# Last foreign tile of an eight-core stack: three key products added by GpSimd, the former tile's closing work inside its sums, the first expert products ahead of the last group

**Profile.** How to read it: one execution, slowest core, us unless ns; L and a number is a source line. 1 busy time by engine, 2 the same in 40 slices (tenths; PEclk the granted TensorE clock), 3 DMA queues, 4 the chain that set the end, 5 groups by cost and what they waited for, 6 DMA issues and landing times.

```text
span 493.7 us, 6638 instructions; the slowest of 8 cores (491.0 to 493.7 us)
## 1 busy us (share of the span) xinstructions
PE 461.5 (93%) x1952; PEld 313.7 (64%) x1952; DVE 389.1 (79%) x625; ACT 251.0 (51%) x440; POOL 326.0 (66%) x317
## 2 busy tenths in 40 slices
PE   7898999999999898989999999988999979998896
PEld 5565555656565553567777867766775657776685
DVE  2789878888989899788987787777788886876343
ACT  1544443645444542175555665544545335468896
POOL 2799998989798989025767768683856636675000
PEclk9999999999999999989999999999999979999899
DMA  7730101101010000143233232221212112120001
GB/s 218 236 106 5 40 6 39 42 2 42 1 42 0 1 1 0 47 135 99 88 90 115 67 116 86 78 101 42 70 64 90 66 62 82 56 86 0 1 1 42
DMA packets 15638, 30.45 MB, mean 62 GB/s; under 512 B 3028, under 2 KB 4452, under 8 KB 15348
## 3 DMA queue, kind: packets, MB, share of 16 engines
q1 hardware_dynamic: 15044, 29.72, 18.9%
q10 hardware_dynamic: 432, 0.28, 0.3%
q0 software_dynamic: 128, 0.04, 0.1%
HBM read 29.21 MB, written 0.82 MB: 61 GB/s over the span
## 4 chain that ended last, share of the span: by engine, by line
PE 58%; DVE 21%; issue 8%; POOL 6%; ACT 5%; DMA 1%; DVEq 0%; POOLq 0%; ACTq 0%
PE bank L1265 9%; PE bank L1457 7%; PE bank L1459 6%; PE bank L1458 6%; PE bank L1294 4%; POOL h_lo L691 3%; PE bank L1187 3%; DVE work L2034 2%; DVE work L2041 2%; PE bank L1170 2%; DVE work L2139 2%; DVE prod_b L1779 2%; PE bank L1330 1%; PE bank L1291 1%; PE bank L1650 1%
## 5 line engine op out<-in xcount | busy, mean ns | idle before, releaser
L691 POOL TENSOR_TENSOR h_lo<-work,h_hi 128x512 fp32r<-128x512 f32 x81 | 106.3, 1315 | 92.2 <-ACT h_hi L943 82.3
L1030 ACT ACTIVATE bank<-bank,vec 128x512 f32<-128x512 f32 x72 | 47.2, 657 | 65.9 <-PE bank L1459 65.8
L1457 PE MATMUL bank<-t_hi,w_lo 128*128 128x512 f32 x162 | 71.6, 442 | 1.0 <-DVE work L2034 0.9
L1459 PE MATMUL bank<-t_hi,w_hi 128*128 128x512 f32 x162 | 65.9, 407 | 0.0
L943 ACT ACTIVATE h_hi<-work 128x512 fp32r<-128x512 f32 x81 | 50.7, 626 | 29.1 <-DVE work L2041 25.1
L1458 PE MATMUL bank<-t_lo,w_hi 128*128 128x512 f32 x162 | 65.4, 404 | 0.0
L593 POOL TENSOR_TENSOR x<-work 128x1024 f32<-128x1024 f32 x28 | 55.6, 1985 | 11.8 <-issue 10.8
L2041 DVE TENSOR_TENSOR work<-work,bank 128x512 f32<-128x512 f32 x72 | 49.5, 687 | 3.3 <-ACT bank L1030 0.8
L593 POOL TENSOR_TENSOR work<-work 128x1024 f32<-128x1024 f32 x21 | 40.6, 1950 | 6.0 <-ACT work L761 5.3
L1457 PEld LDWEIGHTS bank<-t_hi,w_lo 128*128 128x128 f32 x162 | 31.5, 195 | 12.9 <-DVE work L2034 2.9
L2034 DVE SCALAR_TENSOR_TENSOR work<-bank,vec,single_b 128x512 f32<-128x512 f32 x36 | 27.0, 749 | 16.0 <-PE bank L1459 11.9
(11 more groups left out here) (340 smaller groups left out, 1047.3 us busy)
## 6 DMA issues: line engine op xcount, KB each, us to landing
single_b<-gate_rows SPq DMA_DIRECT2D x72, 128.0 KB, 2.9
prod_b<-gate_rows SPq DMA_DIRECT2D x72, 128.0 KB, 2.9
xT<-in_keys_x SPq DMA_DIRECT2D x8, 512.0 KB, 3.7
x<-in_token_x SPq DMA_DIRECT2D x1, 1792.0 KB, 11.1
x<-in_w_moe SPq DMA_DIRECT2D x1, 1728.0 KB, 14.3
x<-in_token_x SPq DMA_DIRECT2D x1, 512.0 KB, 9.5
tern_w<-in_tern_w SPq DMA_DIRECT2D x1, 512.0 KB, 3.8
out<-work SPq DMA_DIRECT2D x4, 128.0 KB, 1.8
```

Source lines behind the costliest of these rows:

```text
L691: pl.tensor_tensor(h_lo[v % DEEP][:], hid[v % DEEP], h_hi[v % DEEP][:].bitcast(F32), ALU.subtract).then_inc(s("h_lo_done"), 1)
L1030: a.activation(gate_bank(v), gate_bank(v), ACT.Silu, bias=vcol("b1", u)).then_inc(s("silu_done"), 1)
L1457: mm(to, w_lo[:, blk, :], hi, start=start, stop=False)
L1459: return mm(to, w_hi[:, blk, :], hi, start=False, stop=stop)
```

**Starting point.**

| what | value |
|---|---|
| time, median of 3 | 495.34 us (495.3 to 495.68) |
| profiled execution: time, span of its slowest core | 495.91 us, 493.7 us |
| PE busy | 461.5 us (93%) |
| VectorE busy | 389.1 us (79%) |
| ScalarE busy | 251.0 us (51%) |
| GpSimd busy | 326.0 us (66%) |
| chain that ended last, by engine | PE 58%, DVE 21%, issue 8%, POOL 6%, ACT 5% |
| L1779, half of a group's product with the queries | 687 ns and 684 ns each |
| last tile's over_keys (L1796) | 1.22 us each |
| PE granted clock, 195 to 212 us; 212 to 216; 216 to 220 | 1.00; 0.72; 0.85 |

**Computes.**

```python
q = softmax(q, axis=-1) * Hs ** (-0.5)
k_exp = exp(k - max(k, axis=2, keepdims=True))
k_exp_cumsum = cumsum(k_exp, axis=2)
kv_outer = einsum('bhtc,bhtd->bhtcd', k_exp, v)
kv_cumsum = cumsum(kv_outer, axis=2)
kv = kv_cumsum / (k_exp_cumsum[..., None] + 1e-09)
xo = einsum('bhtc,bhtcd->bhtd', q, kv)
x = layernorm(x + xo.transpose(0, 2, 1, 3).reshape(Bx, Tx, Dm) @ W_out.T)
logits = x @ gate_w.T                       # top 2 of 16, weights in gatew
for e in range(16):
    h = silu(x @ w1[e].T + b1[e]) * (x @ w3[e].T + b3[e])
    y = y + gatew[:, e:e+1] * (h @ w2[e].T + b2[e])
y = y + (silu(x @ sw1.T + sb1) * (x @ sw3.T + sb3)) @ sw2.T + sb2
x = layernorm(x + y)                        # a second layer follows
```

**Modification.** On each engine: GpSimd adds the last tile's three `before` products into one (`turned_outers`), so TensorE sums one in place of three. Within the last tile's first sum TensorE does the former tile's `group_out`, `router` of the tile before and `project`; `variance` follows the sum, and `normalise` moves from the third group to the first. `router` of the former tile moves into the last tile's third group, with `up_product` of units 0 and 1 behind its sum and `gate_product` of unit 0 in its fourth. VectorE runs `by_query` of groups 3 and 4 back to back, before their `over_keys`. The split of the down weights (`weights_low(2)`) moves behind the first split of tokens. SyncE issues the load of the ternary weights after the second spread of gates, not before the first store; ScalarE's copies of the turned gates stand behind `evac_yc`.

```diff
--- before.py
+++ after.py
@@ -511,9 +511,10 @@
                     sp.dma_start(b2_raw[0:E, :], io["b2"]).then_inc(s("b2_in"), 16)
                     sp.dma_start(w_l1[:], io["w_l1"]).then_inc(s("l1_w_in"), 16)
 
-            sp.wait_ge(s("window_ps"), summed_to(CH * (NF - 1) + 1))
-            sp.dma_start(tern_w[:], io["tern_w"].rearrange("p (b n) -> p b n", n=P)).then_inc(s("tern_in"), 16)
-
+            def ternary_weights():
+
+                sp.wait_ge(s("window_ps"), summed_to(CH * (NF - 1) + 1))
+                sp.dma_start(tern_w[:], io["tern_w"].rearrange("p (b n) -> p b n", n=P)).then_inc(s("tern_in"), 16)
 
             def store(k):
 
@@ -556,6 +557,8 @@
                 if u == 0:
                     rows_of(t)
                 spread_gates(n)
+                if n == 1:
+                    ternary_weights()
 
             for i in range(NW):
                 sp.wait_ge(s("y_out"), i + 1)
@@ -632,6 +635,15 @@
                 for c in range(1, WANT):
 
                     ge(pool, s("window_ps"), summed_to(CH * (t - 2) + c) if n >= 2 else summed_to(CH * NO - 1) if n == 1 else 0)
+                    if t == NF - 1 and c == WANT - 1:
+                        acc = product_at(t, c)
+                        link(outer(t, BLOCK - WANT + c, acc))
+                        for j in range(1, c):
+                            done = pl.tensor_tensor(acc, acc, product_at(t, j), ALU.add)
+                            if j < c - 1:
+                                link(done)
+                        done.then_inc(s("place_done"), 1)
+                        continue
                     outer(t, BLOCK - WANT + c, product_at(t, c)).then_inc(s("place_done"), 1)
 
             for t in range(NO):
@@ -650,7 +662,6 @@
             for t in range(NO + 1, NF):
                 first_outer(t)
                 turned_outers(t)
-            weights_low(2)
 
             def split_tokens(t):
                 pool.wait_ge(s("t_hi_done"), t + 1)
@@ -697,6 +708,7 @@
                 pl.tensor_tensor(x0[:, part_at(i)], x0[:, part_at(i)], res[:, part_at(i)], ALU.add).then_inc(s("sum_done"), 1)
 
             split_tokens(0)
+            weights_low(2)
             for v in range(END):
                 t, u = divmod(v, UNITS)
                 if u == UNITS - AHEAD and t + 1 < NF:
@@ -886,11 +898,6 @@
                     query_exp(1)
                 if t:
                     evac_xo(t - 1)
-                if t == NF - 1:
-                    for k in range(FIRST_TURNS):
-                        n = CH * E * len(TURNS[k])
-                        act.wait_ge(s("first_turn_ps"), k + 1)
-                        a.activation(turned_gates[k][0:n, :], bank[0:n, 2 + k, 0:P], ACT.Copy).then_inc(s("first_turned"), 1)
                 if ahead and t >= NO:
                     evac_values(t + 2)
                 if t >= 2:
@@ -909,6 +916,11 @@
                     evac_yc(t - 1)
                 if ahead:
                     evac_kexp(t + 2, (1,))
+                if t == NF - 1:
+                    for k in range(FIRST_TURNS):
+                        n = CH * E * len(TURNS[k])
+                        act.wait_ge(s("first_turn_ps"), k + 1)
+                        a.activation(turned_gates[k][0:n, :], bank[0:n, 2 + k, 0:P], ACT.Copy).then_inc(s("first_turned"), 1)
                 if t:
                     scale_of(t - 1)
                 if more:
@@ -1273,6 +1285,13 @@
                         for r in range(EARLY, BLOCK - WANT + 1):
                             pe.wait_ge(s("place_done"), LATE * (t - NO) + r - EARLY + 1)
                             summed(tri, single_at(r), False, False)
+                            if r == EARLY:
+                                group_out(g - 1)
+                                router(t - 2)
+                        project(t - 1)
+                        pe.wait_ge(s("place_done"), LATE * (NF - NO))
+                        summed(before, product_at(t, WANT - 1), False, True)
+                        return
                     else:
                         pe.wait_ge(s("place_done"), LATE * (t - NO) + 1)
                         summed(tri, single_at(EARLY), True, False)
@@ -1409,23 +1428,59 @@
                 if t + 2 < NF:
                     queries(t + 2)
 
+            def three(to, blk, hi, lo, start, stop):
+                mm(to, w_lo[:, blk, :], hi, start=start, stop=False)
+                mm(to, w_hi[:, blk, :], lo, start=False, stop=False)
+                return mm(to, w_hi[:, blk, :], hi, start=False, stop=stop)
+
+            def tokens_split(v):
+
+                if v % UNITS == 0:
+                    pe.wait_ge(s("t_hi_done"), v // UNITS + 1)
+                    pe.wait_ge(s("t_lo_done"), v // UNITS + 1)
+
+            def up_product(v):
+                t, u = divmod(v, UNITS)
+                if v == 0:
+                    tokens_split(v)
+                    pe.wait_ge(s("first_turned"), FIRST_TURNS)
+                ge(pe, s("up_done"), v - 1)
+                three(up_bank(v), UP_B + u, t_hi[t % 2][:], t_lo[t % 2][:], True, True).then_inc(s("updone_ps"), 1)
+
+            def gate_product(v):
+                t, u = divmod(v, UNITS)
+                if v:
+                    tokens_split(v)
+                if v == 2:
+                    pe.wait_ge(s("logit_done"), NF - 1)
+                ge(pe, s("hid_done"), v - 2)
+                three(gate_bank(v), GATE_B + u, t_hi[t % 2][:], t_lo[t % 2][:], True, True).then_inc(s("gate_ps"), 1)
+
             for t in range(NF):
                 more, ahead = t + 1 < NF, t + 2 < NF
                 for c in range(CH):
                     g = CH * t + c
-                    if g == CH * (NF - 1) + 1:
+                    if not more and c == 2:
                         bias_sums()
+                        router(t - 1)
                     window_sums(g)
+                    if not more and c == 2:
+                        up_product(0)
+                        up_product(1)
+                    if not more and c == CH - 1:
+                        pe.wait_ge(s("prod_done"), 2 * CH * NF)
+                        gate_product(0)
                     if c == 0 and t < NO:
                         turn_queries(t)
                     if alone(g):
                         keys_and_queries(t)
-                    if g:
+                    if g and g != CH * (NF - 1):
                         group_out(g - 1)
                     state(g)
                     if g == CH * (NF - 1):
+                        variance(t - 1)
                         turn_first_gates()
-                    if c == 0 and t >= 2:
+                    if c == 0 and t >= 2 and more:
                         router(t - 2)
                     if g == 0:
                         queries(1)
@@ -1440,7 +1495,7 @@
                         values(t + 2)
                     if c == 1 and t >= NO and ahead:
                         turn_kexp(t + 2, (0,))
-                    if c == (2 if t < NO else 1) and t:
+                    if c == (2 if t < NO else 1) and t and more:
                         project(t - 1)
                     if c == 1 and t >= NO and ahead:
                         turn_kexp(t + 2, (1,))
@@ -1449,38 +1504,10 @@
                         turn_kexp(t + 2)
                     if t + 1 == NO and c >= 2:
                         turn_kexp(t + 2, (c - 2,))
-                    if c == (CH - 1 if t < NO else 2) and t:
+                    if c == (CH - 1 if t < NO else 2) and t and more:
                         variance(t - 1)
                     if c == CH - 1 and not alone(g):
                         keys_and_queries(t)
-            def three(to, blk, hi, lo, start, stop):
-                mm(to, w_lo[:, blk, :], hi, start=start, stop=False)
-                mm(to, w_hi[:, blk, :], lo, start=False, stop=False)
-                return mm(to, w_hi[:, blk, :], hi, start=False, stop=stop)
-
-            def experts_up(v):
-                t, u = divmod(v, UNITS)
-                k = t % 2
-                if u == 0:
-                    pe.wait_ge(s("t_hi_done"), t + 1)
-                    pe.wait_ge(s("t_lo_done"), t + 1)
-                def up_product():
-                    ge(pe, s("up_done"), v - 1)
-                    three(up_bank(v), UP_B + u, t_hi[k][:], t_lo[k][:], True, True).then_inc(s("updone_ps"), 1)
-
-                if v == 0:
-
-                    pe.wait_ge(s("first_turned"), FIRST_TURNS)
-                    up_product()
-                    router(NF - 2)
-                    pe.wait_ge(s("prod_done"), 2 * CH * NF)
-                if v == 2:
-                    pe.wait_ge(s("logit_done"), NF - 1)
-                ge(pe, s("hid_done"), v - 2)
-                three(gate_bank(v), GATE_B + u, t_hi[k][:], t_lo[k][:], True, True).then_inc(s("gate_ps"), 1)
-                if v:
-                    up_product()
-
             def experts_down(v):
                 t, u = divmod(v, UNITS)
                 k = t % 2
```

(13 more changed lines are left out.)

**Forecast.** The prediction took the handover from attention to experts to be bound by a chain between TensorE and VectorE, no engine full. Its lead of about 3 us, taken from 495.3, gave 492.4 us, range 490.8 to 494.6.

**After the run.** New time over old: 0.9964, so close to no change.

Beside the kernel before on the same chip, the changed kernel took 494.22 us (median of 8) against 495.56 us (8). Each median includes one slow execution, in which the cores of one die ran at a lower granted clock, and the ratio compares the others. It is 0.9964 with a 95% interval of 0.995 to 0.9978: faster by some 1.8 us (1.1 to 2.5), inside the predicted range and short of the predicted 3. The profiled execution took 493.2 us with a span of 491.0 us on its slowest core, core 2, which was also the slowest before (493.7 us).

The account below looks back on a forecast made before the run.

Parts of the forecast that it names:

- the last tile is a chain: Attention's handover to the experts, about 190 to 216 us: no engine full; TensorE's sums, VectorE's query products and a norm alternate.
- its closing norm: Former tile's norm on VectorE in the last tile: from 212.02 us, after a wait for ScalarE, to near 204.4.
- The end of the last products with the queries: VectorE's products for the last tile's four groups: finished near 210.5 us, against 213.9 before.
- The load of ScalarE's table: Start of the experts: VectorE's second expert operation need not wait for this load and ScalarE's first activation; no separate size.
- VectorE busy with the gate operations until 201.0 in both kernels: Before the last tile's first group: VectorE takes that group only after 201.0 us, with or without the change.
- the adds alone move nothing: Last tile's first sum: 3.4 us less on TensorE by itself gains nothing, since VectorE is occupied until 201.0 us.
- the way to a slower kernel: Last tile: late norm holds VectorE, TensorE's clock halves; 4 us lost against 3 won, 496.4 us; slower 0.06.
- the lead lasts through the experts to the end: Expert stage, a TensorE and VectorE pipeline without outside timing: keeps the gain to the end, 495.3 minus 3.
- the lead of VectorE's first operations: Start of the experts: first operation from 215.59 to near 213.3 us, from there VectorE about 3 us ahead.

**Why the direction held and the size came out at 1.8 us, not 3.**

The main cause of the gain: the handover from attention to the experts became shorter, by the two parts together, GpSimd's adds in place of two of TensorE's products and the work moved into the room that this makes. From TensorE's first sum of the last tile to the first low half of a hidden tile (h_lo, GpSimd's first expert operation) it took 27.47 us before and 24.86 us after on every core that kept its clock. A second part came on top: before, five of eight cores fell to half clock right behind the last sum, and their ninth h_lo came 22.3 us after the first in place of 20.8; after the change no core did. The likely reason is that two up products of the experts now stand in TensorE's wait there: with these two alone put behind the first gate product the clock fell there on three of eight cores, the ninth h_lo came 1.0 us later after the first even where it did not, and the median core ended at 490.8 us. Over the executions the median core went from 491.9 to 488.9 us, 3.0 us (492.0 to 489.6 in a second measurement). The time is that of the slowest core, which went only from 493.2 to 492.0, and the measured ratio of 0.9964 is 1.8 us.

- **Right: the last tile is a chain, and its closing norm was what held it.** The layer norm that closes the former tile was forecast to move from 212.02 to about 204.4 us; it ran at 204.66. The end of the last products with the queries was put at 210.5 instead of 213.9; on a core that kept its clock (its tile began 0.8 us earlier) it was 210.2, and on the slowest core 212.45. The load of ScalarE's table was to leave the chain, and it moved from 215.13 to 208.58 us; VectorE's first expert operation came 1.9 us earlier on cores that kept their clock (2.3 forecast), and the first h_lo 2.6.
- **Wrong: VectorE busy with the gate operations until 201.0 in both kernels.** It was 202.3 after. GpSimd's split of the down weights, pushed back by the adds and by its own move, now ran over a VectorE operation of 12 elements, which took 1.51 us in place of 0.17. With that split held back until the gates were done, the operation took 0.17 us, the first h_lo came at 23.68 us on all cores, the median core ended 1.2 us earlier at 487.7, and the kernel took 491.56 us. The forecast had no term for it.
- **Wrong: the adds alone move nothing.** The kernel before with the adds alone had the first h_lo 0.8 us earlier on seven cores, since TensorE reached the second group's sum sooner (VectorE waited 1.02 us for it, not 1.66). It was no faster, 496.71 us (ratio 1.0017, 0.9998 to 1.0036): in its profiled execution one core of the eight fell to half clock ahead of the second group's sum and needed 30.07 us. The changed kernel without the adds needed 27.11 us and took 495.16 us. So alone the two parts bring 0.8 and 0.4 us of handover, together 2.6, and 3.8 once the stall is out: the closing work needs the room that the adds make in the first sum.
- **Named only as the way to a slower kernel: the clock.** The forecast tied a fall to half clock to a late norm, and put it at 4 us. In fact the norm was in time and the clock fell still, on some cores of each execution (2 of 8 in one, 4 of 8 in the other), from 206.4 to 207.7 us on, around the start of the third group's sum. That sum then took 3.40 us in place of 1.96 on the slowest core, and the first h_lo came 1.0 to 1.7 us late. TensorE's 1-, 3- and 16-column products stood just ahead. With the 1- and 3-column ones moved behind and two idle matmuls in their place no core of eight fell, the slowest core ended at 490.5 us, and the kernel took 492.64 us. But no core of eight fell either where the tiny products stayed and only the split of the down weights came later, so what sets off this fall stays open.
- **Wrong on some cores: the lead lasts through the experts to the end.** The forecast had nothing there that could take it back. To the ninth h_lo it held even on the worst core: from the first sum 49.8 us before, 47.1 and 47.3 us in the two profiles after, 2.5 to 2.8 us won in spite of the fall in the tile. But from the ninth to the last h_lo all cores took 210.0 to 210.15 us before, and 208.4 to 212.6 us after, 6 of 16 over 210.5. Between the core that took 212.6 us and the fastest one the difference arose in two stretches, at 332 to 362 us and 388 to 419 us, where each was at half clock over other parts of the work; that the clock is the cause was not tested.

The term mis-sized is thus the lead of VectorE's first operations: "about 3" was 2.6 on cores that kept their clock, out of a true 3.8 less a stall of 1.2, and 1.2 on the slowest core of either profile. The median core gained the forecast 3 us partly by luck, since it did so with the help of the fall behind the last sum that went away, which the forecast had not named. The slowest core lost a part in the tile (1.4 us on the slowest core of the first profile, though the next slowest, without that fall, ended only 0.6 us ahead of it) and a part in the experts (up to 2.6 us on single cores). How the two share the remainder over many executions is not settled, as only two executions of the changed kernel and one of the kernel before were traced.

**What to carry to other kernels.**

Before work is moved to GpSimd or along its queue, look which small VectorE operations it will now run beside, if a chain hangs on them. Not all are held up (a 128x12 scalar operation was, a long reduction was not), and where one is, the price is what is left of GpSimd's instruction, not the length of the small one. When a time is the slowest of eight cores, read every core, and in stretches from a fixed instruction to the end of the kernel: a gain at one place can be real on all cores and be lost on some of them far behind it, as here in the experts. Two edits that each win little can be worth much together, when one makes room on an engine and the other has work to fill it. Independent products put into a wait of TensorE can pay by the clock behind it, even where they bring nothing to the chain themselves.

**What the runs showed of the hardware.**

- A VectorE TENSOR_SCALAR of 128x12 fp32, SBUF to SBUF, took 0.17 us alone and 1.48 to 1.52 us on all 16 cores of the changed kernel's two profiles, where it started beside GpSimd's split, each time ending 0.03 us after GpSimd's instruction. With the adds alone it took 0.28 us, as GpSimd's instruction ended 0.24 us after its start. Operations with PSUM among their operands ran beside the same GpSimd instruction at their usual length, such as the 128x192 gate operation in 0.37 us at 199.35. So did, with the split later, a TENSOR_REDUCE from 128x1024, SBUF to SBUF, in 1.22 us. The Trainium skill, "SBUF — State Buffer", section "SBUF: two separate sides", says that VectorE and GpSimd share a pair of ports as an exclusive lock, held for the whole instruction against a VectorE operation in a two-port mode; by that rule, the traces agree, if the small operation ran in such a mode, which no trace here shows.
- At half clock a 128x512 fp32 sum of four records takes 3.40 to 3.76 us, at full clock 1.98 or less. The fall at the third group's sum came with TensorE waiting at most 0.23 us at a time since 200 us, behind a stretch of small products, and on 6 of 16 cores of one kernel. The Trainium skill, "TensorE: Matmul & The Clock Gate", section "What's actually happening", says that the activity monitor runs free of the program, so that the same kernel meets it differently from run to run; the two profiles of the changed kernel agree.
- In the kernel before, five of eight cores had a fall too, after the last sum, where no core's first h_lo moved (27.47 us on all); the ninth h_lo came 22.3 us after the first in place of 20.8. It stood behind a wait of TensorE of 1.07 us. Over the kernels traced, a fall began between 209 and 217 us on 9 of 24 cores where this wait was 1.07 to 1.87 us, and on 0 of 40 where it was 0.48 us or less.
